# Adjacency of steps 12 to 47 fetched in transfers of two steps

## The edit

Steps 12 to 47 are fetched in 18 transfers of two steps. In DRAM the two steps' rows of one partition lie side by side, so a row of a transfer has 8 KB. In SBUF it lands in two neighbouring slots. The transfer waits until both slots are free, and the masks of both steps wait for its one landing. Steps 0 to 11 and 48 to 63 are fetched as before.

```diff
+DOUBLE = range(12, 48)
...
+def transfer_of(i):
+
+    return i - 1 if i in DOUBLE and (i - DOUBLE.start) % 2 else i
+
+
+def landings_by(i):
+
+    lead = transfer_of(i)
+    return sum(1 for j in range(lead + 1) if transfer_of(j) == j and j % ADJ_SLOTS == lead % ADJ_SLOTS)
...
                 if i == ADJ_SLOTS:
                     sp.wait_ge(s_wts, 1)
+                if transfer_of(i) != i:
+                    continue
+                steps = 2 if i in DOUBLE else 1
                 if i >= ADJ_SLOTS:
-                    sp.wait_ge(s_mask, i - ADJ_SLOTS + 1)
-                sp.dma_start(adj[:, i % ADJ_SLOTS, :], adjT[i, :, :]).then_inc(s_adj[i % ADJ_SLOTS], 16)
+                    sp.wait_ge(s_mask, i + steps - ADJ_SLOTS)
+                slot = i % ADJ_SLOTS
+                rows = adjT[i * P * NQ:(i + steps) * P * NQ].rearrange("(p j q) -> p j q", p=P, q=NQ)
+                sp.dma_start(adj[:, slot:slot + steps, :], rows).then_inc(s_adj[slot], 16)
...
-                act.wait_ge(s_adj[i % ADJ_SLOTS], 16 * (i // ADJ_SLOTS) + 16)
+                act.wait_ge(s_adj[transfer_of(i) % ADJ_SLOTS], 16 * landings_by(i))
```

The layout in DRAM, made on the host:

```diff
-        return np.ascontiguousarray(np.concatenate(steps))
+        flat = []
+        for i in range(NB):
+            if i in DOUBLE:
+                if transfer_of(i) == i:
+                    flat.append(np.concatenate([steps_at(steps, i), steps_at(steps, i + 1)], axis=1).ravel())
+            else:
+                flat.append(steps_at(steps, i).ravel())
+        return np.ascontiguousarray(np.concatenate(flat))
```

More of the change, by code:

```diff
@@ L876, in key_order, with steps_at @@
         return (np.arange(N) + core * NQ) % N
+    def steps_at(steps, i):
+        return steps[0][i] if i < FULL else steps[i - FULL + 1][0]
     def blocks(adj_own, order):
```

## What the kernel has to compute

```python
Wh = h @ W
a1, a2 = (a[:Fout], a[Fout:])
s_key = Wh @ a1
s_qry = Wh @ a2
e = jax.nn.leaky_relu(s_qry[:, None] + s_key[None, :], negative_slope=0.2)
scores = jnp.where(adj > 0, e, jnp.float32(NEG_INF))
attention = jax.nn.softmax(scores, axis=1)
h_prime = attention @ Wh
...
x = _layernorm(x + elu(h_prime), axis=-1)
```

## Baseline

| what | value |
|---|---|
| time, median of 2 runs | 141.34 us (141.07 to 141.62) |
| profiled execution, its own time | 141.16 us |
| its span on the slowest core | 139.4 us (cores 138.7 to 139.4) |
| TensorE matmul busy | 130.4 us (94%) |
| VectorE busy | 116.5 us (84%) |
| ScalarE busy | 106.6 us (76%) |
| GpSimd busy | 53.4 us (38%) |
| DMA | 38.62 MB, 12545 packets, mean 277 GB/s |
| chain that ended last | DMA 58%, ACT 13%, PE 10%, issue 7%, DVE 6% |

### Its profile

How to read it: one execution, slowest core, us unless ns; L and a number is a source line. 1 busy time by engine, 2 the same in 40 slices (tenths; PEclk the granted TensorE clock), 3 DMA queues, 4 the chain that set the end, 5 groups by cost and what they waited for, 6 DMA issues and landing times.

```text
span 139.4 us, 3224 instructions; the slowest of 8 cores (138.7 to 139.4 us)
## 1 busy us (share of the span) xinstructions
PE 130.4 (94%) x1104; PEld 126.9 (91%) x1104; DVE 116.5 (84%) x276; ACT 106.6 (76%) x239; POOL 53.4 (38%) x45
## 2 busy tenths in 40 slices
PE   6987999999999999999999999999999999999930
PEld 6857999999999999999999999999998999999910
DVE  0579999899997769998498899785998878999791
ACT  3259697879899667898786889957799999842772
POOL 2000003300196963066852329790307999200000
PEclk9999999999999999999999999999999999999998
DMA  3899999999999999999999999999999999300012
GB/s 91 243 304 326 347 316 322 359 344 333 335 326 314 317 262 322 330 344 306 334 334 345 323 336 337 286 297 301 354 357 324 326 348 337 146 0 2 30 50 75
DMA packets 12545, 38.62 MB, mean 277 GB/s; under 512 B 1392, under 2 KB 2288, under 8 KB 12528
## 3 DMA queue, kind: packets, MB, share of 16 engines
q1 hardware_dynamic: 12384, 38.15, 84.4%
q10 hardware_dynamic: 144, 0.26, 0.5%
HBM read 37.88 MB, written 0.52 MB: 276 GB/s over the span
## 4 chain that ended last, share of the span: by engine, by line
DMA 58%; ACT 13%; PE 10%; issue 7%; DVE 6%; SPq 3%; ACTq 0%
DMA adj<-adjT 58%; PE acc_b L741 8%; ACT mask L399 8%; DVE wts L564 3%; ACT z_all L416 3%; SPq L270 2%; SPq L257 1%; PE acc_a L810 1%; DVE wts L556 1%; DVE z_all L583 1%; ACT ln_var L474 1%; ACT chunk_sums L448 1%; PE r_ps L800 0%; ACT x_all L482 0%; DVE stats L663 0%
## 5 line engine op out<-in xcount | busy, mean ns | idle before, releaser
L399 ACT ACTIVATE mask<-adj 128x512 bf16<-128x512 int32 (+1 forms) x114 | 70.7, 665 | 15.9 <-DMA adj<-adjT 15.6
L556 DVE SCALAR_TENSOR_TENSOR wts<-r_ps,u,mask 128x512 f32<-128x512 f32 x104 | 71.9, 745 | 10.4 <-ACT mask L399 10.1
L741 PE MATMUL acc_b<-z_all,wts 128*128 128x129 f32 x608 | 71.0, 276 | 1.0 <-DVE wts L556 0.9
L741 PEld LDWEIGHTS acc_b<-z_all,wts 128*128 128x128 f32 x608 | 69.3, 192 | 1.8 <-issue 1.2
L741 PE MATMUL acc_a<-z_all,wts 128*128 128x129 f32 x416 | 48.3, 276 | 0.5 <-DVE wts L564 0.4
L741 PEld LDWEIGHTS acc_a<-z_all,wts 128*128 128x128 f32 x416 | 47.2, 192 | 1.2 <-issue 0.7
L416 ACT ACTIVATE z_all<-x_all,z_all 128x128 f32<-128x128 f32 x64 | 24.3, 389 | 0.0
L306 POOL TENSOR_TENSOR x_acc<-x_acc,x_all 128x512 f32<-128x512 f32 x14 | 17.9, 1278 | 14.9 <-DVE b_arg L550 14.1
L564 DVE SCALAR_TENSOR_TENSOR wts<-r_ps,u,mask 128x512 f32<-128x512 f32 x24 | 16.6, 746 | 2.2 <-ACT mask L399 1.7
L315 POOL TENSOR_TENSOR dot<-x_all,k_key 128x512 f32<-128x512 f32 x9 | 11.4, 1272 | 12.4 <-DVE sk L526 12.4
L325 POOL TENSOR_TENSOR z_all<-z_all,f 128x1032 f32<-128x1032 f32 x5 | 9.5, 1908 | 12.4 <-DVE b_arg L550 12.3
(11 more groups left out here) (71 smaller groups left out, 63.2 us busy)
## 6 DMA issues: line engine op xcount, KB each, us to landing
adj<-adjT SPq DMA_DIRECT2D x64, 512.0 KB, 17.8
x_all<-x SPq DMA_DIRECT2D x15, 256.0 KB, 17.5
out<-x_all SPq DMA_DIRECT2D x3, 128.0 KB, 1.8
x_all<-x ACTq DMA_DIRECT2D x1, 256.0 KB, 3.4
out<-x_all SPq DMA_DIRECT2D x2, 64.0 KB, 1.9
wa_t<-WTa SPq DMA_DIRECT2D x1, 65.0 KB, 3.2
w_in<-W SPq DMA_DIRECT2D x1, 64.0 KB, 17.8
```

What stands on the lines that cost most here:

```text
L399: return nc.scalar.activation(mask[:, i % MASK_SLOTS, lo:hi], adj[:, i % ADJ_SLOTS, lo:hi], ACT.Relu, scale=OPEN)
L556: return nc.vector.scalar_tensor_tensor(out=wts[:, i % W_SLOTS, lo:hi], in0=r[:, lo:hi], scalar=u[:, i:i + 1], in1=mask[:, i % MASK_SLOTS, ...
L741: return nc.tensor.matmul(acc(c, t), lhs, z_all[:, j, :], start=j == START[c] and place(c, t)[2] == 0, stop=j == END[c] - 1, skip_group_ch ...
```

## Expected

The prediction saw TensorE and DMA almost level from 24 to 100 us, with TensorE the limit if loading sped up. Gain 0.4 us and loss 0.6 summed to +0.2 us: 141.5 us, range 139.7 to 143.2.

## Measured

The edit cost 1.2% of the run time.

The changed kernel took 143.06 us (median of 11 runs, 142.16 to 143.92) against 141.43 us (10 runs, 140.69 to 142.63) for the kernel before beside it: ratio 1.0118, 95% interval 1.0082 to 1.0154. It is slower, clear of the noise, though by less than 2%. The profiled execution took 143.28 us.

The account below looks back on a forecast made before the run.

Parts of the forecast that it names:

- a gain of 0.4 us: From 100 to 110 us, TensorE ran 82 matmuls against some 89 usual, 0.8 us to win back; gain put at 0.4 us.
- a loss of 0.6: Near 100 us TensorE runs short and ScalarE has no slack, so a late second mask costs 0.6 us.
- hidden by finished weights, except near 100 us: Most of the second mask's delay, up to 1.6 us, was to be covered by weight blocks already finished for TensorE.
- TensorE's full busy share between 24 and 100 us: TensorE never idle there, about 114 ns per matmul; little of ScalarE's 15.6 us of waiting was said to reach it.
- a pair's first step: Issued only when the pair's second slot is free, it was to start and land about one step later, some 1.8 us.
- the second mask: After a pair lands, ScalarE has two steps to do, 3.2 us, so this mask comes up to 1.6 us later.
- The engines of the DMA stayed full: With ten transfers or so queued (17.8 us of latency over 1.8), the DMA engines were expected to stay full.

## Review

### Why the prediction was right in its verdict and wrong in its place

The forecast was 141.5 us, no change worth 2%, in a range of 139.7 to 143.2. The time, 143.06, lies in it, 0.14 us under its upper end, and within 2% of before. But the kernel is measurably slower: the forecast was a gain of 0.4 us and a loss of 0.6, +0.2 us in sum, and the measured difference is 1.6 us. The width of the range covered this, not the sum.

**The main cause.** Two steps now share one landing, so the mask of the first step of a pair waits for the data of the second. At the first pair, step 12's mask starts 1.6 us later in the median of the cores (31.5 to 32.3 us before, 33.0 to 34.3 after). Loading and TensorE run level there, next to no finished weights are in stock, and TensorE stands still for 0.5 to 2.3 us on every core. This is shown: with the common landing alone, and all transfers single, 4 KB rows and issued as before, the kernel was 0.67% slower with the same gap; with only the first of the eighteen pairs it was 0.49% slower. The whole change measured 1.18% at first and 0.63% on another chip. So the common landing alone makes up the whole of the smaller figure and somewhat more than half of the larger. Its interval is wide, 0.35 to 0.99%, and whether the longer rows or the later pairs add to it is not resolved.

The Trainium skill, page "DMA: Bandwidth & Descriptors", section "Why a DMA increments its semaphore by 16 and not by 1", says that only the full count of a transfer's semaphore means that all its data has landed. The trace agrees: step 12's mask starts only when the pair is in, at 34.34 us on core 0, where the transfer was issued at 15.29 and landed at 34.32.

**The step that failed** was that most of the late mask "is hidden by finished weights, except near 100 us". The forecast took TensorE's full busy share between 24 and 100 us for a stock of weights. There was next to none: a mask 1.6 us late left TensorE idle for about 1.45 us. The full busy share was read from two stretches of one core; over 40 to 100 us that core was busy for 59.82 of 60 us. Near 100 us nothing was lost. The forecast did see that a pair's first step would land about one step (1.8 us) later, but gave the later issue as the reason and no price to it; it priced only the second mask. The later issue alone cost nothing (ratio 0.9986), and it is the first mask that is late, by the common landing. The second mask starts 1.35 us after the first on cores 0 and 7, where the forecast had up to 1.6. The loss term, put at 0.6 us, is a gap of about 1.45 us in the median core of the profiled execution (with some of it won back) and of 2.25 us on the slowest.

**Later pairs.** The forecast let each late mask cost or be hidden on its own. In fact the first gap leaves TensorE about a step behind the loading, and behind that the later pairs hide: from 40 to 100 us six of eight cores were busy for 59.8 of 60 us or more, and all eight when the change was run again. With the pairs only from step 24 on, the gap came at 56 to 60 us, at the first pair there was, 1.5 to 2.2 us on all cores.

**The slowest core.** A term that the forecast lacked: in the profiled execution one core lost its full clock after a gap of 2.25 us, with a granted clock of 0.65 over the next 4 us, and its span became 141.4 us where the median core had 139.75. With that gap filled by work that the result does not need, no core ran at a mean clock under 0.983 (0 of 96, against 5 of 88), but the time stayed the same, 142.55 to 142.60 us. Executions of the change with such a core were 0.75 us longer in one measurement and 1.1 us in the other. The filling, on the other hand, took longer than the gap on most cores. How much of the 1.6 us is the clock's is open.

**What held.** The engines of the DMA stayed full (share 0.99 to 1.00 from 40 to 100 us), and issuing a pair when its second slot is free cost nothing measurable: with that later issue alone the ratio was 0.9986 (0.9955 to 1.0017). A small gain near 100 us was there too: 88 matmuls in ten microseconds on seven of eight cores instead of 85.5 in the median, about 0.3 us for the 0.4 forecast. But the faster loading is not shown to be its reason. With the common landing alone and rows of 4 KB it was 91 or 92, so being late is enough for TensorE to wait less there.

The 1 MB transfers with 8 KB rows loaded at 328 to 332 GB/s instead of 319 to 326. The Trainium skill, same page, section "Rules for kernel authors", advises at least 1 MiB per DMA for the most bandwidth. The trace agrees on the rate, while the time went the other way: TensorE was already busy for nearly all of the stretch from 40 to 100 us and had to pay for the landing.

### What to carry to other kernels

A busy share of 100% does not say that an engine has work in stock: here TensorE was busy throughout, and 1.6 us of delay still became 1.45 us of gap. Look at how long before its use each input was ready, because that is what a coarser transfer is paid from. Joining two transfers delays the first half by the time that the second takes to arrive, here 1.6 us, and here the first place where the joined form follows the single one paid it. Two ways out suggest themselves, neither of them tried here: joining only where a lead has been shown, or releasing the halves separately.

### What the runs showed of the hardware

Transfers of 1 MB with rows of 8 KB, instead of 512 KB with rows of 4 KB, raised the loading rate of a full set of DMA engines by 2 to 3% (319 to 326 GB/s before, 328 to 332 after), with all eight cores loading. Row length and transfer size were not told apart.

Waits of TensorE of about 2 us were followed by a granted clock near 0.6 over the next 4 us on some cores and not on others. After 2.25 us on one core of the change it was 0.65. In the kernel with only the first pair joined it was 0.60 to 0.62 on three cores, after waits of 2.15 to 2.4 us, while two others kept 1.00 after waits of 1.9 and 2.4 us.
